# State-space chunk loop: the second half's silus in one row ahead of chunk 8, the folded block copied plainly first, chunk 0's low parts ahead of the last gate

## Chip, cores and metric

One core of one Trainium2 chip runs the whole kernel. The metric is the device time of one launch in microseconds (us), as the median of several runs. Engines are called TensorE (PE, and PEld for its weight loads), VectorE (DVE), ScalarE (ACT), GpSimd (POOL) and SyncE (SP).

## The reference, cut to what matters

Input `x` is 2 sequences of 1024 tokens of width 128. Four layers follow one another, each fed by a layer norm and added to the stream: attention, an eight-expert feed-forward layer, a state-space layer (Mamba-2 in its chunked form) and the expert layer again. The change touches the state-space layer alone:

```python
u = rmsnorm(x, norm_w);  zxbcdt = u @ in_proj_w.T
z, xBC, dt = split(zxbcdt)                 # 256, 512, 4 columns
conv = causal depthwise conv of xBC, 4 taps
xBC = silu(conv + conv_b)                  # xs (256), B (128), C (128)
dt = softplus(dt + dt_bias);  A = -exp(A_log)
y = ssd(xs * dt, dt * A, B, C) + D * xs    # chunked scan with decays exp(segment sums)
y = rmsnorm(y * silu(z), gnorm_w)
return res + y @ out_proj_w.T
```

## The kernel before

The kernel is written engine by engine: each engine has one fixed list of instructions, in an order set by hand, and waits on semaphores where it needs another engine's result. Nothing is reordered at run time, so an instruction that waits holds all that stand behind it on its engine. No DMA takes part in the stretch that changes, and SyncE and GpSimd's DMA queue have nothing to do there.

**Layout.** Channels lie on partitions and tokens along the free axis. `xbc` holds four blocks of 128 channels (j = 0 and 1 are xs, j = 2 is B, j = 3 is C, called OWN) for both sequences b. Each sequence is cut into halves h of 512 tokens. A block of 512 tokens is projected by TensorE into one PSUM bank, and ScalarE takes it from there. The list `projections` (L396) gives the order n: n = 0 to 7 are the four blocks of the first halves (h = 0), n = 8 to 15 are the eight gate blocks (z), and n = 16 to 23 are the four blocks of the second halves (h = 1). `early` (L399) is 16: the first 16 run before the chunk loop, the other 8 run inside it, in iterations i = 0 to 3, two in each, all through bank 3.

**Convolution.** For blocks 0 to 2 ScalarE copies the projection to `before_conv` (L1387) and makes the first tap (L1395); VectorE adds the other three taps (L1079); ScalarE then applies the silu in place (`activate`, L1401), once for each of the six units of a half. The block OWN is different: TensorE does its convolution itself, with four shifted products of a folded weight that accumulate in the bank (`project`, L1776), so ScalarE needs only one silu with a bias, straight from PSUM (L1382). Two semaphores are counted there: `m_fold` by the silu's end, and `m_zc` (the bank is free) by an increment behind a wait for that silu (L1384, L1385).

**Chunk loop.** The scan takes 16 chunks of 128 tokens, the two sequences in turn (chunk i is tile i // 2 of sequence i % 2), so chunks 0 to 7 use first halves and chunks 8 to 15 second halves. In iteration i:
- TensorE (`chunk_a`, L1807) waits for the activated blocks of that half (`m_xbc`, and `m_fold` for the block OWN), transposes them (L1816), multiplies the segment matrix in two parts, high (L1822, made by GpSimd at L725) and low (L1824, made by ScalarE in `low_segments`, four copies, L1410), and forms C against B (L1831). Then come a projection (i below 4), `chunk_b` of chunk i - 1 (L1853, L1857, L1863), a second projection, `before_chunk` (L1842) and `chunk_c` of chunk i - 3 (L1871, L1873).
- ScalarE copies B out (`b_tok`, L1435), takes the exponential of the segment sums (`decay`, L1440), makes the low parts of chunk i + 1 (L1410), in iterations 5 and 8 runs the three silus of the second half of sequence 0 or 1 (L1444 to L1447), then in iterations 0 to 3 takes two projections, makes first taps, and squares `yg` of chunk i - 1 (`ysq`, L1459).
- VectorE makes `y_before` of chunk i - 1 (L1121), then `cb` (L1103), `xd` (L1107) and `mix`, which is `decay` times `cb` (L1111), then, for chunk i - 1, the new state, `y_dx` and `yg` (L1141 to L1155), with one tap of a second-half unit in each of three places up to iteration 6 (L1083), and from iteration 3 on pieces of the output and of the next layer norm.
- GpSimd makes high parts, scaled inputs (`xdd`), old states and small powers.

ScalarE's functions come in tables: silu and exp need different ones, and a table load is put automatically ahead of an instruction whose function the loaded table lacks. Ahead of the loop, ScalarE runs `projected(0)` to `projected(15)` (L1413), the last being a gate (silu), waits for `m_bc`, makes the low parts of chunk 0 (L1427) and then takes the exponentials `grown` (L1428) and `decay` of chunk 0. `low_segments(0)` waits for `m_sp` at 18, which VectorE counts at L1035 when the low halves of the decays are written. TensorE's own list waits for `m_zc` at 16 (L1805) between the last projection of the early ones and chunk 0.

Of the kernel before, what the change touches and what calls it, by code (L numbers as in the profile page):

```python
# [10 lines left out]
ACT = mybir.ActivationFunctionType  # L11
# [3 lines left out]
BATCH, SEQ, D = 2, 1024, 128  # L15
TOK = BATCH * SEQ
TILES = TOK // P
BT = SEQ // P
# [19 lines left out]
CONV = XC + 2  # L38
# [5 lines left out]
HALF = 512  # L44
# [23 lines left out]
def bass_hybrid(nc, t, out, stage=9):  # L68

    ctx = ExitStack()  # L70
    with ctx:
        def sb(name, shape, dt=F32):
            return ctx.enter_context(nc.sbuf_tensor(name, shape, dt))
# [4 lines left out]
        def sem(name):  # L78
            return ctx.enter_context(nc.semaphore(name))
# [49 lines left out]
        conv_b = sb("conv_b", [P, CONV])  # L129
# [60 lines left out]
        xbc = sb("xbc", [P, CONV, TOK])  # L190
# [110 lines left out]
        m_zc = sem("m_zc")  # L301
# [17 lines left out]
        m_fold = sem("m_fold")  # L319
# [23 lines left out]
        def past(eng, semaphore, value):  # L343

            if not isinstance(value, int) or value > 0:
                eng.wait_ge(semaphore, value)
# [43 lines left out]
        def hs(f, e, i):  # L390
# [5 lines left out]
        projections = ([(0, b, j) for b in range(BATCH) for j in range(CONV)] +  # L396
                       [(h, b, CONV + j) for h in range(2) for b in range(BATCH) for j in range(XC)] +
                       [(1, b, j) for b in range(BATCH) for j in range(CONV)])
        early = len(projections) - BATCH * CONV  # L399


        OWN = CONV - 1
# [6 lines left out]
        def convolved(u):  # L409

            return u // (CONV * BATCH), u // CONV % BATCH, u % CONV

        def conv_out(u):
            h, b, c = convolved(u)
            return xbc[:, c, b * SEQ + h * HALF:b * SEQ + (h + 1) * HALF]

        def chunk_tile(i):

            return (i % 2) * BT + i // 2
# [811 lines left out]
        def _(act):  # L1231
# [116 lines left out]
            def state_space(kt):  # L1348
# [27 lines left out]
                def projected(n):  # L1376

                    h, b, j = projections[n]
                    act.wait_ge(m_zx, n + 1)
                    src = bank[n % 4] if n < early else bank[3]  # L1380
                    if j == OWN:
                        act.activation(xbc[:, j, b * SEQ + h * HALF:b * SEQ + (h + 1) * HALF], src, ACT.Silu,  # L1382
                                       bias=conv_b[:, j:j + 1]).then_inc(m_fold, 1)
                        act.wait_ge(m_fold, BATCH * h + b + 1)  # L1384
                        act.sem_inc(m_zc, 1)  # L1385
                    elif j < CONV:
                        act.activation(before_conv[:, j, b, TAPS - 1 + h * HALF:TAPS - 1 + (h + 1) * HALF], src, ACT.Copy).then_inc(m_zc, 1)  # L1387
                    else:
                        act.activation(gate[:, j - CONV, b * SEQ + h * HALF:b * SEQ + (h + 1) * HALF], src,
                                       ACT.Silu).then_inc(m_zc, 1)  # L1390

                def first_tap(u):
                    h, b, c = convolved(u)
                    act.wait_ge(m_zc, early * h + u % (CONV * BATCH) + 1)
                    act.activation(conv_out(u), before_conv[:, c, b, h * HALF:h * HALF + HALF], ACT.Copy,  # L1395
                                   scale=conv_w[:, c, 0:1]).then_inc(m_tap, 1)

                def activate(u):
                    c = convolved(u)[2]
                    act.wait_ge(m_conv, units.index(u) + 1)  # L1400
                    act.activation(conv_out(u), conv_out(u), ACT.Silu, bias=conv_b[:, c:c + 1]).then_inc(m_xbc, 1)  # L1401

                def low_segments(i):

                    T = chunk_tile(i)
                    if i == 0:
                        act.wait_ge(m_sp, 18)
                    past(act, m_df, i - 1)
                    for h in range(SHEADS):
                        ins = act.activation(seg[:, i % 2, 1, h, :], upto[:], ACT.Copy, scale=decay_parts[:, 1, T, h:h + 1].bitcast(F32))  # L1410
                    ins.then_inc(m_ub, 1)

                for n in range(early):  # L1413
                    projected(n)
                    if 1 <= n <= CONV * BATCH and n - 1 in units:
                        first_tap(n - 1)
                    if n == 1:
                        act.wait_ge(m_lt, 1)
                        act.activation(dtT[:], bank[4], ACT.Copy).then_inc(m_lc, 1)
                    if n == 2:  # L1420
                        act.wait_ge(m_dt, 2)
                        act.activation(sp_tmp[:, 1, :], sp_tmp[:, 5, :], ACT.Exp).then_inc(m_de, 1)
                    if 4 <= n < 4 + CONV * BATCH and n - 4 in units:
                        activate(n - 4)

                act.wait_ge(m_bc, 1)
                low_segments(0)  # L1427
                act.activation(grown[:].rearrange("p a t h -> p (a t h)"), bank[7][:, 0:2 * TILES * SHEADS], ACT.Exp).then_inc(m_E, 1)  # L1428
                for i in range(TILES + 1):
                    r = i % 2  # L1430
                    if i < TILES:

                        act.wait_ge(m_tp, i + 1)
                        past(act, m_s, i - 1)
                        act.activation(b_tok[:, r, :], bank[0][:, INNER:INNER + STATE], ACT.Copy).then_inc(m_B, 1)  # L1435

                        act.wait_ge(m_df, i + 1)
                        past(act, m_xdd, i - 1)
                        past(act, m_M, i - 1)
                        act.activation(decay[:, r, :, :].rearrange("p h n -> p (h n)"), bank[2], ACT.Exp).then_inc(m_L, 1)  # L1440
                        if i + 1 < TILES:
                            low_segments(i + 1)

                    if i in (5, BT):  # L1444
                        b = int(i == BT)
                        for u in range(CONV * BATCH + CONV * b, CONV * BATCH + CONV * b + OWN):
                            activate(u)  # L1447
                    if i < 4:
                        projected(early + 2 * i)
                        projected(early + 2 * i + 1)  # L1450
                    if i < BATCH * CONV:

                        for u in ((0, 1) if i == 0 else (i + 1,)):
                            if CONV * BATCH + u in units:
                                first_tap(CONV * BATCH + u)
                    if i >= 1:
                        act.wait_ge(m_yg, i)
                        past(act, m_o, i - 3)
                        act.activation(ysq[:, (i - 1) % 3, :, :], yg[:, (i - 1) % 3, :, :], ACT.Square).then_inc(m_sq, 1)  # L1459
# [3 lines left out]
            if stage >= 2:  # L1463
                state_space(2)
# [481 lines left out]
```

## Time and profile before

| what | value |
|---|---|
| median of 3 runs | 778.28 us (778.18 to 780.41) |
| the profiled execution's own time | 781.1 us |
| its span from first to last instruction | 779.0 us, mean granted TensorE clock 0.946 |
| busy over the span | PE 667.7, DVE 574.0, ACT 436.7, POOL 200.9 us |
| state-space projections and chunk loop | 534 to 664 us of the span: DVE 99.7, PE 107.8, ACT 81.2, POOL 60.4 us busy in these 130 us |

All views are of the one profiled execution. A row of the timeline gives the start, the length, the engine, the line, the operation, what is written and read, and how many like instructions it joins; in brackets stands how long the engine was idle before it, and who released it. The granted clock is given as a share of TensorE's full 2.4 GHz, so 0.50 is its lower level of 1.2 GHz.

### The profile page before, as it was taken

Reading aid. Unit: us, or ns where it says so; the run is one execution under the profiler, and the core shown is the slowest. Engines: PE = TensorE matmul, PEld = TensorE weight load, DVE = VectorE, ACT = ScalarE, POOL = GpSimd, SP = SyncE. Lnnn points to the kernel's source line nnn. Section 1 sums busy time; section 2 is a strip of 40 time slices with the busy share of each in tenths; the row PEclk is TensorE's granted clock in tenths of the full one; section 3 lists DMA queues with packets and bytes.
Section 4 is the critical chain, followed back from the end, with each engine's and each line's share of the span. In section 5 each row is a group of like instructions: output and inputs, shape, how many; then the busy total and the mean of one; then the engine's idle time right before and its main releaser. Section 6 shows DMA issues by size and latency. Waiting matters only on the chain.

```text
span 779.0 us, 13740 instructions
## 1 busy us (share of the span) xinstructions
PE 667.7 (86%) x5252; PEld 359.9 (46%) x5252; DVE 574.0 (74%) x1097; ACT 436.7 (56%) x845; POOL 200.9 (26%) x242
## 2 busy tenths in 40 slices
PE   5398999999999999999977888937778798887991
PEld 3143333333333333333323576724336687365781
DVE  3689999999999999999515963338666889795332
ACT  1134988888888888888973311215777653411210
POOL 4334300000000000000100461542134667145242
PEclk9699999999999999999996999977999999999896
DMA  4220232222333356530000113020000000012204
GB/s 125 46 36 2 30 76 51 49 52 52 54 56 56 56 75 77 58 49 14 3 1 0 32 52 96 29 76 2 0 0 1 2 1 1 1 42 66 74 31 125
DMA packets 43001, 32.13 MB, mean 41 GB/s; under 512 B 10476, under 2 KB 38168, under 8 KB 42936
## 3 DMA queue, kind: packets, MB, share of 16 engines
q1 hardware_dynamic: 38360, 25.53, 17.8%
q0 software_dynamic: 2368, 4.41, 1.6%
q10 hardware_dynamic: 2208, 1.31, 0.6%
q8 instruction: 42, 0.69, 0.4%
q14 instruction: 23, 0.19, 0.1%
HBM read 12.74 MB, written 9.86 MB: 29 GB/s over the span
## 4 chain that ended last, share of the span: by engine, by line
PE 50%; DVE 18%; issue 9%; ACT 8%; POOL 7%; DMA 5%; SPq 2%; ACTq 1%; POOLq 0%; DVEq 0%
PE obank L1581 16%; PE ebank L1565 8%; PE mbank L1542 7%; POOL y_dram L706 5%; DVE before L931 4%; PE tbank L1565 4%; DVE before L929 2%; DMA ks<-halves 2%; DVE xbc L1079 2%; ACT probs L1293 2%; PE mbank L1726 1%; DVE negmax L828 1%; PE mbank L1776 1%; ACT o_sb L1301 1%; PE mbank L1593 1%
## 5 line engine op out<-in xcount | busy, mean ns | idle before, releaser
L828 DVE TENSOR_REDUCE negmax<-mbank 128x2 f32<-128x1024 f32 x256 | 311.3, 1225 | 22.9 <-PE mbank L1542 21.2
L1293 ACT ACTIVATE probs<-ebank 128x512 f32<-128x512 f32 x325 | 185.6, 597 | 42.3 <-PE tbank L1565 18.2
L1581 PE MATMUL obank<-probs,values 128*32 128x256 f32 x2048 | 163.4, 391 | 7.1 <-ACT o_sb L1301 5.3
L1565 PE MATMUL ebank<-qs,ks 64*128 64x512 f32 x325 | 123.3, 496 | 0.2 <-ACT probs L1293 0.2
L1542 PE MATMUL mbank<-ks,qs 62*128 62x512 f32 x512 | 107.9, 406 | 16.0 <-DMA ks<-halves 14.1
L1293 ACT ACTIVATE probs<-tbank 128x512 f32<-128x512 f32 x170 | 101.5, 597 | 12.2 <-PE ebank L1565 6.4
L1581 PEld LDWEIGHTS obank<-probs,values 128*32 128x32 f32 x2048 | 40.8, 108 | 96.1 <-issue 56.4
L1565 PE MATMUL tbank<-qs,ks 64*128 64x512 f32 x170 | 84.4, 497 | 0.0
L1565 PEld LDWEIGHTS ebank<-qs,ks 64*128 64x128 f32 x325 | 45.6, 183 | 61.1 <-ACT probs L1293 52.0
L1542 PEld LDWEIGHTS mbank<-ks,qs 62*128 62x128 f32 x512 | 50.3, 187 | 29.0 <-issue 15.7
L670 POOL TENSOR_TENSOR x<-x,att 128x128 f32<-128x128 f32 x16 | 7.3, 457 | 212.1 <-DVE att L850 212.1
L1318 ACT ACTIVATE hidden<-mbank,b1T 128x320 f32<-128x320 f32 x28 | 14.8, 527 | 77.6 <-PE mbank L1726 77.6
L695 POOL DMA_INDIRECT sorted_dram<-xn,slot x32 | 40.3, 1259 | 65.7 <-DVE slot L916 58.4
L706 POOL DMA_INDIRECT y_dram<-y_sb,dest x42 | 39.4, 939 | 63.5 <-DVE y_sb L993 54.4
L1565 PEld LDWEIGHTS tbank<-qs,ks 64*128 64x128 f32 x170 | 31.1, 183 | 33.4 <-ACT probs L1293 29.2
L931 DVE TENSOR_SCALAR before<-prow,r 128x512 bf16<-128x512 f32 x96 | 39.2, 479 | 0.0
L1726 PE MATMUL mbank<-sortedT,w 128*128 128x320 f32 x112 | 36.0, 471 | 0.0
L1668 PE MATMUL obank<-w,hidden 128*128 128x128 f32 x256 | 33.5, 281 | 1.8 <-DVE y_sb L986 1.8
L1693 PEld LDWEIGHTS mbank<-onehot,before 128*128 128x128 bf16 x512 | 21.3, 96 | 27.6 <-DVE before L931 10.6
L1079 DVE SCALAR_TENSOR_TENSOR xbc<-before_conv,conv_w,xbc 128x512 f32<-128x512 f32 x36 | 29.9, 829 | 5.4 <-ACT xbc L1395 5.0
L1693 PE MATMUL mbank<-onehot,before 128*128 128x8 bf16 x512 | 24.8, 167 | 7.3 <-DVE before L929 4.2
L1668 PEld LDWEIGHTS obank<-w,hidden 128*128 128x128 f32 x256 | 30.1, 191 | 2.1 <-issue 2.1
(265 smaller groups left out, 1006.6 us busy)
## 6 DMA issues: line engine op xcount, KB each, us to landing
w<-in_L_ffn_W_dram SPq DMA_DIRECT2D x16, 256.0 KB, 4.4
qs<-halves SPq DMA_DIRECT2D x62, 64.0 KB
ks<-halves SPq DMA_DIRECT2D x62, 64.0 KB
sorted_dram<-zeros SPq DMA_DIRECT2D x2, 1120.0 KB, 12.3
y_dram<-y_sb SPq DMA_DIRECT2D x8, 256.0 KB, 2.7
gathered<-y_dram SPq DMA_DIRECT2D x8, 256.0 KB, 3.9
sorted_x<-sorted_dram SPq DMA_DIRECT2D x14, 129.0 KB, 2.4
x<-in_L_attn_a_x_dram SPq DMA_DIRECT2D x2, 512.0 KB, 5.5
```

The lines of the kernel that those rows point to most:

```text
L695: pool.indirect_dma_start(sorted_dram[f][:, :], bass.IndirectOffsetOnAxis(ap=slot[:, i:i + 1], axis=0), xn[:, i, :], None).then_inc(s_scat ...
L706: pool.indirect_dma_start(y_dram[f][:, :], bass.IndirectOffsetOnAxis(ap=dest[0:n, e, m:m + 1], axis=0), y_sb[0:n, yi % 2, m, :], None).the ...
L828: dve.tensor_reduce(negmax[:, p % 2, :, h, i], mbank[:, max_item(m) % 2, :].rearrange("p (u n) -> p u n", u=2), AX.X, ALU.max, negate=True ...
L931: ins = dve.tensor_scalar(before[:, n % RANK_RING, :], columns, pj, None, ALU.is_lt if g < j // 4 else ALU.is_le)
L1079: ins = dve.scalar_tensor_tensor(conv_out(u), before_conv[:, c, b, h * HALF + w:h * HALF + w + HALF], conv_w[:, c, w:w + 1], conv_out(u), ...
L1293: act.activation(probs[:, s % PROB_RING, e % 2, e % 4 // 2 * HALF:(e % 4 // 2 + 1) * HALF], bank_of(item), ACT.Exp, scale=ATT_SCALE).then_ ...
L1542: ins = pe.matmul(mbank[:, item % 2, u * HALF:(u + 1) * HALF], qs[k, slot, i * P:(i + 1) * P], ks[k, slot, h * HALF:(h + 1) * HALF], start ...
L1565: pe.matmul(bank_of(item), ks[k, slot, i * P:(i + 1) * P], qs[k, slot, h * HALF:(h + 1) * HALF], start=True, stop=True).then_inc(s_efill, 1)
L1581: ins = pe.matmul(bank[6][q:q + VCOLS, first:first + HALF // 2], values_flat[:, v:v + VCOLS], probs[:, s % PROB_RING, u, h * HALF + first: ...
L1668: ins = pe.matmul(bank[6][:, (i % 4) * D:(i % 4 + 1) * D], hidden[:, g % 2, c, (i % 4) * P:(i % 4 + 1) * P], w2[:, 0, c, :], start=(c == 0 ...
L1693: ins = pe.matmul(bank[g][:, i * EXPERTS:(i + 1) * EXPERTS], before[:, n % RANK_RING, i * P:(i + 1) * P], onehot[:, j, :], start=(j == 0 a ...
L1726: pe.matmul(bank[i][:, 0:CAP], w1[:, e, i * P:(i + 1) * P], sortedT[:, (e - 1) * CAP:e * CAP], start=True, stop=True).then_inc(s_h, 1)
```

## The change

In the second halves the block OWN is no longer activated when it leaves PSUM: it is copied with its bias added (function Identity), and this copy itself counts `m_zc`. The silu follows later, in place, by the new `activate_folded(b)`, which waits for that copy and counts `m_fold`. The silus of iteration 5 and of iteration 8 are gone from there; all eight of the second halves (for b = 0 the folded block and three units, then the same for b = 1) stand in iteration 7 behind the low parts of chunk 8. The first halves stay as they were. And the low parts of chunk 0 stand ahead of the last early projection (n = 15) instead of behind the wait for `m_bc`. The other engines' lists are unchanged.

```diff
@@ projected(n)
-                    if j == OWN:
+                    if j == OWN and h == 1:
+                        act.activation(xbc[:, j, b * SEQ + HALF:(b + 1) * SEQ], src, ACT.Identity,
+                                       bias=conv_b[:, j:j + 1]).then_inc(m_zc, 1)
+                    elif j == OWN:
                         act.activation(xbc[:, j, b * SEQ + h * HALF:b * SEQ + (h + 1) * HALF], src, ACT.Silu,
                                        bias=conv_b[:, j:j + 1]).then_inc(m_fold, 1)
                         act.wait_ge(m_fold, BATCH * h + b + 1)
@@ after activate(u)
+                def activate_folded(b):
+
+                    part = xbc[:, OWN, b * SEQ + HALF:(b + 1) * SEQ]
+                    act.wait_ge(m_zc, projections.index((1, b, OWN)) + 1)
+                    act.activation(part, part, ACT.Silu).then_inc(m_fold, 1)
+
@@ ahead of the chunk loop
                 for n in range(early):
+                    if n == early - 1:
+                        low_segments(0)
                     projected(n)
...
                 act.wait_ge(m_bc, 1)
-                low_segments(0)
                 act.activation(grown[:].rearrange("p a t h -> p (a t h)"), bank[7][:, 0:2 * TILES * SHEADS], ACT.Exp).then_inc(m_E, 1)
@@ in the chunk loop, behind low_segments(i + 1)
-                    if i in (5, BT):
-                        b = int(i == BT)
-                        for u in range(CONV * BATCH + CONV * b, CONV * BATCH + CONV * b + OWN):
-                            activate(u)
+                    if i == BT - 1:
+                        for b in range(BATCH):
+                            activate_folded(b)
+                            for u in range(CONV * BATCH + CONV * b, CONV * BATCH + CONV * b + OWN):
+                                activate(u)
```

## Rows read from the trace of the kernel before

**Rows 1.** Chain that ended last, 594 to 608 us: shares of the stretch by line.

```profile
by line: ACT L1440 18.3%; issue 17.0%; ACT decay L1440 12.1%; ACT xbc L1401 9.6%; ACT L1401 9.2%; ACT seg L1410 8.3%; DVE xbc L1079 7.9%; ACT b_tok L1435 5.5%; DVE y_dx L1149 3.7%; ACT xbc L1395 3.5%; DVE yg L1155 3.1%; DVE state L1141 2.4%
```

**Rows 2.** Groups of instructions, ScalarE, 561 to 627 us: busy, mean ns | idle before.

```profile
L1440 ACT ACT_TABLE_LOAD x4 | 5.1, 1283 | 0.1
L1382 ACT ACT_TABLE_LOAD x2 | 2.6, 1283 | 0.0
L1401 ACT ACT_TABLE_LOAD x2 | 2.6, 1283 | 0.0
```

**Rows 3.** Timeline, VectorE, chunks 12 and 13.

```profile
639.39 0.69 DVE L1111 TENSOR_TENSOR mix<-decay,cb 128x512 f32<-128x512 f32 x1
643.54 0.69 DVE L1111 TENSOR_TENSOR mix<-decay,cb 128x512 f32<-128x512 f32 x1
```

**Rows 4.** Timeline, ScalarE, VectorE and TensorE, up to chunk 0.

```profile
530.52 1.65 ACT L1371 ACTIVATE gate<-x,shift,norms 128x128 f32<-128x128 f32 x4 [16.61 <-DVE shift L1055]
...
558.27 2.04 ACT L1389 ACTIVATE gate<-mbank 128x512 f32<-128x512 f32 x4
560.97 0.60 ACT L1389 ACTIVATE gate<-mbank 128x512 f32<-128x512 f32 x1 [0.66 <-PE mbank L1781]
561.72 1.28 ACT L1410 ACTIVATE seg<-upto,decay_parts 128x128 fp32r<-128x128 f32 x4
...
553.70 0.23 DVE L1035 TENSOR_TENSOR decay_parts<-log_decay,decay_parts 128x64 fp32r<-128x64 f32 x1
...
563.05 0.50 PE L1824 MATMUL mbank<-seg,after_r 128*128 128x512 f32 x1 [0.29 <-ACT seg L1410]
```

**Rows 5.** Timeline, ScalarE and VectorE, around chunk 2.

```profile
576.00 0.69 ACT L1382 ACTIVATE xbc<-mbank,conv_b 128x512 f32<-128x512 f32 x1 [2.49 <-PE mbank L1776]
...
577.44 0.40 ACT L1459 ACTIVATE ysq<-yg 128x256 f32<-128x256 f32 x1
...
579.31 0.60 ACT L1440 ACTIVATE decay<-mbank 128x512 f32<-128x512 f32 x1
...
579.94 0.69 DVE L1111 TENSOR_TENSOR mix<-decay,cb 128x512 f32<-128x512 f32 x1 [1.48 <-ACT decay L1440]
```

**Rows 6.** Timeline, VectorE, chunk 4.

```profile
594.93 0.41 DVE L1107 TENSOR_TENSOR xd<-mbank,dt 128x256 f32<-128x256 f32 x1
596.19 0.69 DVE L1111 TENSOR_TENSOR mix<-decay,cb 128x512 f32<-128x512 f32 x1 [0.84 <-ACT decay L1440]
```

**Rows 7.** Timeline, VectorE, chunk 6.

```profile
607.27 0.41 DVE L1107 TENSOR_TENSOR xd<-mbank,dt 128x256 f32<-128x256 f32 x1
607.75 1.01 DVE L1111 TENSOR_TENSOR mix<-decay,cb 128x512 f32<-128x512 f32 x1
```

**Rows 8.** Timeline, ScalarE and VectorE, silus of iteration 5 and chunks 7 to 10.

```profile
602.78 1.95 ACT L1401 ACTIVATE xbc<-xbc,conv_b 128x512 f32<-128x512 f32 x3
...
612.09 1.27 ACT L1410 ACTIVATE seg<-upto,decay_parts 128x128 fp32r<-128x128 f32 x4
...
618.86 0.77 DVE L1111 TENSOR_TENSOR mix<-decay,cb 128x512 f32<-128x512 f32 x1
620.95 0.42 DVE L1155 TENSOR_TENSOR yg<-y_dx,gate 128x256 f32<-128x256 f32 x1
...
626.14 0.69 DVE L1111 TENSOR_TENSOR mix<-decay,cb 128x512 f32<-128x512 f32 x1 [0.37 <-ACT decay L1440]
...
630.68 1.54 DVE L1111 TENSOR_TENSOR mix<-decay,cb 128x512 f32<-128x512 f32 x1
```

**Rows 9.** Timeline, GpSimd, high parts of chunk 11.

```profile
630.63 1.04 POOL L725 TENSOR_TENSOR seg<-upto,decay_parts 128x512 fp32r<-128x512 f32 x1
```

**Rows 10.** Windows of TensorE: busy us (instructions), granted clock, DMA share, GB/s.

```profile
583.00:586.00 3.00, 2.48 (x9) 0.50 0.00 0
601.20:603.50 2.30, 2.25 (x16) 1.00 0.01 4
613.10:617.10 4.00, 3.96 (x16) 0.57 0.00 0
```

## The prediction

> **What bounds the kernel now.** I read the page's busy times first, then the chain of waits over the chunk loop, then each engine's timeline around the eight instructions that change. No engine is busy throughout the loop, so a change there is worth what it moves on the chain. Around iteration 5 that chain runs mostly through ScalarE: two table loads (listed under L1401 and L1440), three silus and the exponentials lead it [rows 1]. From 561 to 627 us there are eight loads of 1283 ns under these three lines [rows 2]. The change keeps two of the eight and removes six: both of L1382, three of L1440, one of L1401. But a chain names only the last to arrive. So for each removed load I ask how long VectorE's product `mix`, which needs ScalarE's `decay`, really stood still for it. That is the bracket on a `mix` row. From chunk 12 on nothing of the change is left, and `mix` follows `mix` by 643.54 - 639.39 = 4.15 us [rows 3]; I use that as the undisturbed pitch.
>
> **A, low parts ahead of the last gate.** Four copies (1.28 us) move, with their wait for `m_sp`. The wait is met: VectorE wrote the low halves at 553.70 + 0.23 = 553.93, and ScalarE comes free at 558.27 + 2.04 = 560.31 [rows 4]. There it idles 0.66 us for TensorE's last projection, and the copies now use that time. The table load to exp began at the low parts' end, 561.72 + 1.28 = 563.00. Now the copies end at 560.31 + 1.28 = 561.59 and the gate, 0.60 us long, at 562.19; the load behind it comes 0.8 us earlier, or 1.0 if neighbours overlap by 0.1, as the silus of iteration 5 do [rows 8]. Queued behind the later gate is TensorE's wait for the sixteenth bank, so chunk 0's transposes start about 0.5 us later. The low-part product lacked its input for 0.29 us [rows 4] and no longer does, so it ends some 0.2 us later, just when the exponential wants it. Bounds: 1.0 with all overlaps, 0.4 if this product, 0.50 us long in the row, takes nearly twice that. I take 0.8. Nothing takes it back up to chunk 2, since ScalarE's copies and first taps free the bank and feed VectorE all that way.
>
> **B, chunk 2.** The silu of the folded block is now a copy with a bias. Its own table load costs nothing before: ScalarE idles 2.49 us for TensorE's folded product afterwards [rows 5]. What counts is the load back to exp, which stands between `ysq` at 577.44 and `decay` at 579.31: 1.28 us. `mix` waited 1.48 us for that `decay` [rows 5], so all of it is gained. The silu also made ScalarE wait for its own end: from its start to `ysq` are 577.44 - 576.00 = 1.44 us for it and a tap, while instructions of this size follow each other by (1.95 - 0.69) / 2 = 0.63 us where nothing waits between [rows 5, 8]. Two are 1.26, another 0.2 us. The price of Identity from PSUM with a bias isn't in the trace at this size: the silu with the same operands took 0.69, and four Identity instructions of a quarter of the width took 1.65 together, 0.41 each [rows 4, 5]; between these ends it is 0.2 us either way, of which I take none. B is 1.5 us, bounds 1.28 and 1.6. The next to be late is VectorE's run of taps, which moves along.
>
> **C, chunk 4.** The same load goes from under `decay` of chunk 4. `mix` waited 0.84 us for it [rows 6]. Then `xd` is next: it ends at 595.34, and `mix` could start there, or 0.07 later, the distance at chunk 6 [rows 7]. So of 1.28 only 0.78 to 0.85 arrives; I take 0.8.
>
> **D, iteration 5.** Two loads and three silus go, 4.5 us of ScalarE, and the chain promises as much. But VectorE is full there: `xd` of chunk 6 starts at 607.27 and ends at 607.68, `mix` starts at 607.75 without a bracket [rows 7]. The three taps per iteration cover ScalarE's detour. I take 0.1, the distance between the two being 0.07 (bounds 0 and 0.1).
>
> **E, the batch in iteration 7 and what goes from iteration 8.** The low parts of chunk 8 end at 612.09 + 1.27 = 613.36 [rows 8]. Then one load (614.64), and eight silus at 0.63 and an overlap of 0.06 at the end: 619.7. The first four free TensorE at about 617.2, and it came to chunk 8 no earlier than that before, at the end of a slow stretch (613.1 to 617.1, granted clock 0.57) [rows 10]; the wait for `m_xbc` there costs nothing, and the covering work is that stretch. Behind the batch on ScalarE stand `ysq` of chunk 6, `b_tok` and `decay` of chunk 8 with the load back to exp; from `ysq` to `decay` took 1.87 with such a load [rows 5]. `decay` starts near 621.5 and ends 0.6 later, so `mix` of chunk 8 starts at 622.1 instead of 618.86 [rows 8]: 3.2 us lost. But iteration 8 is now bare. `yg` starts 620.95 - 618.86 = 2.09 us after `mix` and takes 0.42, `ysq` to `decay` without a load is 0.59, `decay` 0.60: 3.7 us, so `mix` of chunk 9 starts near 625.8, before 626.14 (0.3 gained). Chunk 9 to 10 took 4.54 with TensorE still partly slow; at 4.15 another 0.4 comes. E is a gain of 0.7, bounds 0.3 (the 4.54 stays) and 1.1 (chunk 10 to 11, whose `mix` took 1.54 in place of 0.69, loses its excess too) [rows 3, 8].
>
> **Sum.** 0.8 + 1.5 + 0.8 + 0.1 + 0.7 = 3.9 us, bounds 2.8 and 4.7. Behind the loop all work moves along unchanged. The profiled execution took 781.1 us, so it would take 777.2; that execution was 2.8 above the median of 778.28, against which it is 774.4, bounds 775.5 and 773.6.
>
> On the loads a page speaks otherwise. By the rows a load is 1283 ns with 0.1 us of idle time over four of them ahead of it [rows 2], the whole price. The Trainium skill, ScalarE: Activation LUTs, section "What ACT_TABLE_LOAD costs", puts a drain of about 1380 ns beside it, 2.66 us for a switch; this trace does not show that drain, and if it were hidden B would give, by that page's figure, an estimated 1.4 us more, 773.0.
>
> **The rivals.**
> *Mostly given back.* A slow stretch of TensorE lands on new work. The granted clock fell to 0.50 in 583 to 586 and to 0.57 in 613.1 to 617.1; the later one took 4.00 us for the 16 matmuls that 601.2 to 603.5 did in 2.30 [rows 10]. With shifted idle times such a stretch may fall on the folded product ahead of chunk 4, or on chunks 9 and 10: 1.7 us, which from the low bound of 775.5 gives 777.2. For it: chunk 9 now starts after a longer wait. Against: TensorE idles less around chunk 2. It decides from about 2 us of gain lost, so the low bound is needed as well.
> *More than the sum.* The slow stretch of 583 to 586 goes: 2.48 us of busy PE at half speed, up to 1.2 us on top of the best case, 772.4. Or a load holds ScalarE longer than its row says; against that, `mix` of chunk 2 waited 1.48 us in all, only 0.2 more than the load [rows 5].
> *Identity draws loads.* If a load stood ahead of each copy, B's and C's loads would stay: 3.9 - 2.1 = 1.8, 776.5. Against it: four Identity instructions ran between exponentials and copies at 530.52, 0.41 us each, with nothing between them [rows 4].
> *Slower: VectorE and GpSimd fall into step.* `mix` takes 0.69 us when alone, and 1.54 at chunk 10, where GpSimd's high parts started 0.05 us earlier [rows 8, 9], 0.85 more. The batch shifts `decay` against GpSimd from chunk 8 on. If all eight `mix` from 8 to 15 are caught, 8 x 0.85 = 6.8 us come on top: 781.2. It is slower than before from 3.9 / 0.85, five of eight. Against it: the two pitches from that row to chunk 12 took 639.39 - 630.68 = 8.71 us for 8.30, so only 0.4 of the 0.85 arrived [rows 3, 8]; at 0.4 all eight cost 3.2, and 777.6. The Trainium skill, SBUF — State Buffer, section "SBUF: two separate sides", says of this pair that whichever starts first holds the shared port for the whole instruction and the other blocks; the 1.54 us row agrees.
>
> **How the numbers follow.** A measurement of this kernel can tell about 0.3% from no change, 2.3 us: faster is below 775.9, slower above 780.6. The forecast, 774.4 within its bounds, has 0.62; more than the sum 0.09, of it 0.01 for dearer loads; mostly given back 0.16 (a quarter of it still faster); loads at Identity 0.03; falling into step 0.10 (0.07 above 780.6, 0.03 about 777.6). Faster is 0.62 + 0.09 + 0.04 = 0.75, the same 0.12 + 0.03 + 0.03 = 0.18, slower 0.07. The range runs from the best case, 772.4, to 777.6, where the mild rivals end; outside are the slower case and little else.
>
> **What would show it.** In the new profile: of the eight loads of [rows 2] two, both around the batch; the load ahead of `grown` some 0.8 us earlier; no bracket for `decay` at `mix` of chunks 2 and 4; in chunk 6 `mix` still right behind `xd`; eight silus in one row of 5 us; from the end of chunk 8's low parts to its `mix` 8.7 us instead of 5.5; `mix` 8 to 9 in 3.7 us instead of 7.3. It is wrong if chunks 5 to 7 come faster (then D was ScalarE's work), if chunk 8 to 9 takes over 5 us, or if `mix` grows beyond 1 us in chunks 11 to 15.

## The result, and the profile after

The change makes the kernel faster: **772.06 us** (median of 5 runs, 771.43 to 773.39) against 778.28 (777.24 to 781.96 in 5 runs beside them), a ratio of 0.991 [0.988, 0.994]. That is 2.3 us below the forecast and 0.3 below the lower end of its range.

| profiled execution | before | after |
|---|---|---|
| its own time, us | 781.1 | 771.4 |
| its span, us | 779.0 | 769.4 |
| from the start of the row of four gates (L1389, L1392 after) to `mix` of chunk 15, us | 93.59 | 88.01 |

The spans differ by 9.6 us, the stretch of the change by 5.58. Of the other 4.0, 0.7 lie ahead of it and 3.3 behind. One piece of these is a row of products of the second expert layer, 7.23 us in the one profile and 4.57 in the other, where the change edits nothing; the last section comes back to it. So the loop alone is read here, by the distance from one chunk's `mix` to the next. Distances that changed by 0.15 or less are left out (together they are -0.06).

| us | gates to mix 0 | 1 to 2 | 2 to 3 | 3 to 4 | 7 to 8 | 8 to 9 | 9 to 10 | 10 to 11 | gates to mix 15 |
|---|---|---|---|---|---|---|---|---|---|
| before | 7.00 | 7.83 | 6.75 | 9.50 | 5.33 | 7.28 | 4.54 | 4.55 | 93.59 |
| after | 6.49 | 6.18 | 6.43 | 8.43 | 8.38 | 3.45 | 3.63 | 4.15 | 88.01 |
| gained | 0.51 | 1.65 | 0.32 | 1.07 | -3.05 | 3.83 | 0.91 | 0.40 | 5.58 |

The distances around chunk 8 rest on three rows of `mix` not shown so far, those of chunks 7 and 11 before and, below them, that of chunk 7 after:

```profile
613.53 1.18 DVE L1111 TENSOR_TENSOR mix<-decay,cb 128x512 f32<-128x512 f32 x1
635.23 0.69 DVE L1111 TENSOR_TENSOR mix<-decay,cb 128x512 f32<-128x512 f32 x1
```

```profile
609.34 1.17 DVE L1111 TENSOR_TENSOR mix<-decay,cb 128x512 f32<-128x512 f32 x1
```

The chain of waits after, in the stretch from chunk 5's `mix` to chunk 6's (shares by line; the last `mix` is counted whole though the window ends in it, so they add up to more than 100%); it answers to [rows 1]:

```profile
by line: DVE xbc L1079 41.7%; DVE mix L1111 28.4%; issue 8.7%; DVE y_dx L1149 8.7%; DVE yg L1155 7.1%; DVE y_before L1121 5.6%; DVE state L1141 5.6%; DVE cb L1103 3.3%; DVE x L1168 1.1%; DVE xd L1107 1.0%; DVE ysum L1160 0.9%; DVEq L346 0.8
```

Where ScalarE's loads and silus led, VectorE's taps lead now, and the distance from chunk 5 to 6 stayed (6.10, now 5.95). Removing what the chain names had moved the chain to the next engine, as term D said.

ScalarE's table loads after, 555 to 625 us, against [rows 2] (L1438 is the one under `grown`, which the kernel before has as well, outside the eight):

```profile
L1438 ACT ACT_TABLE_LOAD x1 | 1.3, 1283 | 0.0
L1410 ACT ACT_TABLE_LOAD x1 | 1.3, 1283 | 0.0
L1450 ACT ACT_TABLE_LOAD x1 | 1.3, 1283 | 0.0
```

The timeline after, of ScalarE, VectorE and TensorE, in order of time (start, length, as in [rows 4 to 8]):

```profile
557.57 2.04 ACT L1392 ACTIVATE gate<-mbank 128x512 f32<-128x512 f32 x4
559.47 1.28 ACT L1419 ACTIVATE seg<-upto,decay_parts 128x128 fp32r<-128x128 f32 x4
560.64 0.60 ACT L1392 ACTIVATE gate<-mbank 128x512 f32<-128x512 f32 x1
561.26 1.28 ACT L1438 ACT_TABLE_LOAD   x1
...
562.85 0.63 PE L1842 MATMUL mbank<-xbc 128*128 128x128 f32 x2
563.09 0.60 ACT L1450 ACTIVATE decay<-mbank 128x512 f32<-128x512 f32 x1
563.52 0.29 DVE L1103 TENSOR_TENSOR cb<-mbank,upto 128x128 f32<-128x128 f32 x1 [6.61 <-PE mbank L1842]
563.73 0.42 DVE L1107 TENSOR_TENSOR xd<-mbank,dt 128x256 f32<-128x256 f32 x1
564.06 0.68 DVE L1111 TENSOR_TENSOR mix<-decay,cb 128x512 f32<-128x512 f32 x1
...
574.87 0.69 ACT L1382 ACTIVATE xbc<-mbank,conv_b 128x512 f32<-128x512 f32 x1 [3.79 <-PE mbank L1787]
576.07 0.40 ACT L1470 ACTIVATE ysq<-yg 128x256 f32<-128x256 f32 x1
576.53 0.59 ACT L1450 ACTIVATE decay<-mbank 128x512 f32<-128x512 f32 x1
577.16 0.69 DVE L1111 TENSOR_TENSOR mix<-decay,cb 128x512 f32<-128x512 f32 x1
...
603.09 0.41 DVE L1107 TENSOR_TENSOR xd<-mbank,dt 128x256 f32<-128x256 f32 x1
603.42 1.16 DVE L1111 TENSOR_TENSOR mix<-decay,cb 128x512 f32<-128x512 f32 x1
...
607.90 1.27 ACT L1419 ACTIVATE seg<-upto,decay_parts 128x128 fp32r<-128x128 f32 x4
609.19 1.28 ACT L1410 ACT_TABLE_LOAD   x1
610.49 0.63 ACT L1410 ACTIVATE xbc<-xbc 128x512 f32<-128x512 f32 x1
...
613.38 1.94 ACT L1404 ACTIVATE xbc<-xbc,conv_b 128x512 f32<-128x512 f32 x3
615.79 1.28 ACT L1450 ACT_TABLE_LOAD   x1
617.72 0.69 DVE L1111 TENSOR_TENSOR mix<-decay,cb 128x512 f32<-128x512 f32 x1 [1.49 <-ACT decay L1450]
621.17 0.69 DVE L1111 TENSOR_TENSOR mix<-decay,cb 128x512 f32<-128x512 f32 x1
624.80 0.68 DVE L1111 TENSOR_TENSOR mix<-decay,cb 128x512 f32<-128x512 f32 x1
628.95 0.69 DVE L1111 TENSOR_TENSOR mix<-decay,cb 128x512 f32<-128x512 f32 x1
```

Nothing stands ahead of the copy at 574.87: Identity drew no load. `decay` of chunk 2 follows `ysq` by 0.46 us instead of 1.87 [rows 5], and `mix` has lost its bracket. In chunk 6 `mix` still stands right behind `xd`, as in [rows 7]. The batch runs from the load at 609.19 to 615.32, and `mix` of chunk 8 comes 8.55 us after the end of the low parts (609.17), where 8.7 was forecast.

Windows of TensorE after (busy us, instructions, granted clock, DMA share, GB/s):

```profile
558.50:564.00 5.50, 5.22 (x14) 0.50 0.00 0
579.00:585.00 6.00, 4.62 (x26) 1.00 0.01 3
609.00:612.60 3.60, 3.60 (x14) 0.54 0.00 0
618.00:628.00 10.00, 8.93 (x66) 1.00 0.01 2
```

Against [rows 10], the half clock around chunk 3 is gone (second row); the one ahead of chunk 8 is still there (third row), now beside the row of silus; and through chunks 9 and 10 the clock is full. What it was there in the kernel before, the window around chunk 9 shows:

```profile
623.40:627.10 3.70, 3.70 (x19) 0.56 0.00 0
```

So two questions are open: what each part gives by itself, and how much of the gain is TensorE's clock.

### The profile page after: what moved, and what is told of

Same layout as the page of the kernel before. It is cut to its first block, busy times and chain, and to the rows that moved or that the text cites. A ratio compares the mean times of both kernels' runs of the same rounds, so it can differ in the third digit from the quotient of the medians.

```text
span 769.4 us, 13733 instructions
## 1 busy us (share of the span) xinstructions
PE 660.2 (86%) x5252; PEld 355.4 (46%) x5252; DVE 573.4 (75%) x1097; ACT 429.0 (56%) x841; POOL 199.0 (26%) x242
## 4 chain that ended last, share of the span: by engine, by line
PE 48%; DVE 20%; issue 9%; ACT 7%; POOL 7%; DMA 6%; SPq 2%; ACTq 1%; POOLq 0%; DVEq 0%
PE obank L1592 16%; PE ebank L1576 8%; PE mbank L1553 7%; POOL y_dram L706 5%; DVE before L931 4%; PE tbank L1576 4%; DMA ks<-halves 2%; DVE before L929 2%; DVE xbc L1079 2%; ACT probs L1293 2%; DVE negmax L828 1%; PE mbank L1787 1%; PE mbank L1737 1%; ACT o_sb L1301 1%; PE mbank L1604 1%
## 5 line engine op out<-in xcount | busy, mean ns | idle before, releaser
L1737 PE MATMUL mbank<-sortedT,w 128*128 128x320 f32 x112 | 33.4, 444 | 0.0
```

The lines of the kernel that those rows point to most:

```text
L1737: pe.matmul(bank[i][:, 0:CAP], w1[:, e, i * P:(i + 1) * P], sortedT[:, (e - 1) * CAP:e * CAP], start=True, stop=True).then_inc(s_h, 1)
```

## The experiments

All times are medians; ratios are against the kernel before on the same chip, and can differ a little from the quotient of two medians. "Loop" is the distance from the row of four gates to `mix` of chunk 15, 93.59 us before and 88.01 after. The distances come from one profiled execution each, which need not be a typical one.

### The parts one by one

**Only the low parts moved.** The edit in the kernel before:

```diff
                 for n in range(early):
+                    if n == early - 1:
+                        low_segments(0)
                     projected(n)
...
                 act.wait_ge(m_bc, 1)
-                low_segments(0)
```

> Only the low parts of chunk 0 move ahead of the last gate. Measure: the loop, from the start of the row of four gates to the start of the last mix (93.59 us before, 88.01 after). Theory, parts add: 0.4 to 0.5 us less, about 93.1, all of it gained by chunk 1, since the slow TensorE stretch there goes on longer. Rival, the move was worth the forecast 0.8 and something else in the changed kernel took it back: 92.8 or less. Time: within 0.1% of before.

Measured: ratio 0.996 [0.993, 0.999], loop 91.33. `mix` 0 comes at 6.49, exactly as after: A is 0.51. The loop has 2.26 in all, mostly because `mix` 7 to 8 fell from 5.33 to 3.87: the slow stretch of TensorE ahead of chunk 8 stood at 604 to 607 in this profile, where it made chunk 6 0.21 late, which chunk 7 gave back. Another 0.32 came at chunk 3, whose slow stretch is gone too. No part of this edit acts on those chunks directly, and this is the first hint that such stretches cost time and that they move from profile to profile.

**Only the plain copy**, its silu ahead of the units where those already stood:

```diff
                     if i in (5, BT):
                         b = int(i == BT)
+                        activate_folded(b)
                         for u in range(CONV * BATCH + CONV * b, CONV * BATCH + CONV * b + OWN):
```

(and the hunk of the diff that makes the copy.)

> Only the plain copy of the folded block; its silus run with the units' silus in iterations 5 and 8, where those stood before. Theory: chunk 2 comes 1.6 us earlier, chunk 4 about 1 us more, chunk 3 some 0.3 by a TensorE clock that stays up; iteration 5 pays about 0.5 for a fourth silu that VectorE no longer covers, iteration 8 another 0.55: the loop takes 93.59 - 3.0 + 1.05 = 91.6 us, about 2 us less. Rival, VectorE covers iteration 5 fully: 91.1. Rival, the copies gain only because the batch is gone from iteration 5: 93 or more.

Measured: ratio 0.997 [0.994, 1.000], loop 90.02. Chunk 2 takes 6.18 and chunk 4 8.43, the same as after: 1.65 and 1.07 less. The fourth silu in iteration 5 makes chunk 6 0.54 late (6.64 for 6.10), where `mix` now waits for `decay`:

```profile
606.47 0.69 DVE L1111 TENSOR_TENSOR mix<-decay,cb 128x512 f32<-128x512 f32 x1 [0.61 <-ACT decay L1449]
```

VectorE covered ScalarE's detour with almost nothing to spare. But chunk 7 came 0.33 sooner behind it (5.45 for 5.78), so one silu more, 0.6 us long, cost 0.21 over both. Again 7 to 8 took 3.88, without its slow stretch, which is most of what the loop did better than expected.

**Only the row of silus**, with the folded block as before:

```diff
-                    if i in (5, BT):
-                        b = int(i == BT)
-                        for u in range(CONV * BATCH + CONV * b, CONV * BATCH + CONV * b + OWN):
-                            activate(u)
+                    if i == BT - 1:
+                        for b in range(BATCH):
+                            for u in range(CONV * BATCH + CONV * b, CONV * BATCH + CONV * b + OWN):
+                                activate(u)
```

> Only the batch: six silus (the folded block keeps its silu at the projection) in iteration 7 instead of three in 5 and three in 8. Theory: mix of chunk 8 comes 1.9 us later against chunk 7 than before (5.3 becomes 7.2), but chunks 8 to 9 take 3.5 instead of 7.3, 9 to 10 3.6 instead of 4.5 and 10 to 11 4.15 instead of 4.55; iteration 5 gives 0.1. The loop takes 93.59 - 3.3 = 90.3 us. Rival, the forecast's own E (chunks 9 and 10 at the late pitch of 4.15): 1.8 us less with two silus fewer, 91.8.

Measured: ratio 0.995 [0.993, 0.998], loop 90.32. The distances from 7 on are 7.34, 3.45, 3.63, 4.15, against 5.33, 7.28, 4.54, 4.55: the row alone brings 3.13 us from chunk 8 on. The prediction gave E 0.7, for a row longer by the two folded silus.

**The change without the move of the low parts** (`low_segments(0)` back behind the wait for `m_bc`):

```diff
-                    if n == early - 1:
-                        low_segments(0)
...
                 act.wait_ge(m_bc, 1)
+                low_segments(0)
```

> The changed kernel without the move of the low parts. Theory, parts add: the loop takes 88.01 + 0.45 = 88.5 us. Rival, the move is worth 0.8 or more once the rest is faster: 88.8 or more. Time: 0.5 to 1 us slower than the changed kernel, about 0.993 of before.

Measured: 773.25, ratio 0.992 [0.989, 0.994], loop 88.49: the loop is 0.48 above that of the change, which is A once more. Here 7 to 8 took 8.38 too, although the clock was full all the way from chunk 1 to chunk 8.

The three parts alone shorten the loop by 2.26, 3.57 and 3.27 us, 9.10 together, where the change has 5.58. Most of the excess is 7 to 8, which lost its slow stretch in two of these profiles (1.46 and 1.45); in the change the row of silus stands there, and the stretch beside it costs nothing.

### What the slow stretches cost

In the kernel before, TensorE idles in each of the chunks 4 to 6 for `y_before`, and ahead of chunk 9 for a silu. Its timeline there:

```profile
601.25 0.71 PE L1857 MATMUL ebank<-ident,y_before 128*128 128x128 f32 x4 [1.69 <-DVE y_before L1121]
607.21 0.71 PE L1857 MATMUL ebank<-ident,y_before 128*128 128x128 f32 x4 [1.69 <-DVE y_before L1121]
613.14 0.84 PE L1857 MATMUL ebank<-ident,y_before 128*128 128x128 f32 x4 [1.69 <-DVE y_before L1121]
...
623.37 0.52 PE L1816 MATMUL mbank<-ident,xbc 128*128 128x128 f32 x3 [2.10 <-ACT xbc L1401]
```

Behind the third wait and behind the last one the half clock began. The waits do not bring it every time: in the runs with only the copy, and without the move of the low parts, TensorE waits 1.04, 1.69 and 1.69 us for chunks 4, 5 and 6, as in the changed kernel, and no slow stretch follows up to chunk 8. If these idles make it nonetheless, unread products in them take it away without touching anything else. The kernel before, with three such products in each 1.69 us wait:

```diff
                     if c > 0:
+                        if i in (4, 5, 6):
+                            for _ in range(3):
+                                pe.matmul(bank[4][:, 2 * P:4 * P], ident[:], winT[:, 0:2 * P], start=True, stop=True,
+                                          skip_group_check=True)
                         pe.wait_ge(m_yb, i - 1)
```

> The kernel before, with three TensorE products that nobody reads in each of the 1.69 us waits of chunks 4, 5 and 6 for y_before. Theory (the slow TensorE stretch around 613 to 617 follows those idle times, lies on the chain and hides part of what the batch costs): the granted clock stays up there, chunk 7 to 8 takes 3.9 us instead of 5.33, the loop 92.1 us instead of 93.6, and the time falls by about 1.4 us as far as most runs of the kernel before have that stretch; by less if only some have. Rival (the stretch is off the chain, or comes from elsewhere): 7 to 8 stays at 5.3.

Measured: **ratio 0.9964 [0.994, 0.998]**, 2.8 us (the medians, 777.19 and 779.43, differ by 2.2), for work that nobody reads. VectorE's timeline from chunk 7, TensorE's filled wait, and TensorE's windows:

```profile
611.53 1.56 PE L1857 MATMUL ebank<-winT,ident 128*128 128x256 f32 x6
613.29 0.71 PE L1861 MATMUL ebank<-ident,y_before 128*128 128x128 f32 x4 [0.20 <-DVE y_before L1121]
613.68 1.18 DVE L1111 TENSOR_TENSOR mix<-decay,cb 128x512 f32<-128x512 f32 x1
617.56 1.36 DVE L1111 TENSOR_TENSOR mix<-decay,cb 128x512 f32<-128x512 f32 x1
624.97 0.69 DVE L1111 TENSOR_TENSOR mix<-decay,cb 128x512 f32<-128x512 f32 x1 [0.92 <-ACT decay L1440]
628.43 0.69 DVE L1111 TENSOR_TENSOR mix<-decay,cb 128x512 f32<-128x512 f32 x1
632.60 0.69 DVE L1111 TENSOR_TENSOR mix<-decay,cb 128x512 f32<-128x512 f32 x1
```

```profile
613.60:617.60 4.00, 4.00 (x33) 1.00 0.00 0
621.00:628.00 7.00, 5.78 (x46) 1.00 0.01 2
```

Up to chunk 7 nothing moved; then 7 to 8 takes 3.88 instead of 5.33, 9 to 10 3.46 instead of 4.54, 10 to 11 4.17 instead of 4.55 (8 to 9 7.41, 0.13 more). The loop is 90.83, 2.76 less, as much as the ratio gives for the whole kernel. Since the stretches come and go, one profile could have lost them by chance; against that stand the 12 runs of this kernel and 28 of the one before, from which the ratio is taken, and that of the eleven profiles here without these products nine have a slow stretch between the first of the three waits and chunk 8, of the three with them none. So both slow stretches lay on the chain: 1.45 us at chunk 8 and 1.3 over chunks 9 to 11. The 1.54 us of `mix` at chunk 10 [rows 8] went with them: that collision with GpSimd is gone as well, as if it had followed from them.

The same products in the changed kernel:

> The same products in the changed kernel. Theory: the clock stays up, but chunk 8 waits for ScalarE's row of silus, so 7 to 8 stays at 8.38 and the loop at 88.0 us; the time is that of the changed kernel. Against the kernel above the changed kernel is then worth 4.1 us of loop, near the forecast, not 5.6. Rival (the slow stretch counted in the changed kernel too): 7 to 8 at 7.5 or less.

Measured: 772.71, ratio 0.993 [0.991, 0.996], loop 88.00; the change has 88.01. The clock ahead of chunk 8 is now full:

```profile
609.20:613.00 3.80, 2.47 (x16) 1.00 0.00 0
```

and yet 7 to 8 takes 8.37, as with the half clock: ScalarE's row of silus is longer than the slow stretch and covers it. So with full clock from chunk 7 on in both kernels, the change is worth 90.83 - 88.00 = **2.83 us** in the loop, and the other 2.75 of its 5.58 are slow TensorE that is off the chain. (The slow stretch around chunk 3 is still in the kernel before with filled waits; 0.32 of the 2.83 is that.)

**Only the wait ahead of chunk 9 filled**, in the kernel before:

```diff
                     past(pe, m_B, i)
+                    if i == BT + 1:
+                        for _ in range(14):
+                            pe.matmul(bank[0][:, 3 * P:4 * P], ident[:], winT[:, 0:P], start=True, stop=True)
                     pe.wait_ge(m_xbc, units_done(c // (BT // 2), b))
```

> The kernel before, and 14 small TensorE products that nobody reads, put where TensorE waits 2.1 us for chunk 9's silus. Measure: distances of mix. Theory (the slow TensorE stretch that follows that wait is what made chunks 9 to 10 late): the granted clock stays up in chunks 9 and 10, and 9 to 10 takes 4.0 us or less instead of 4.54; 10 to 11 may stay at 4.55, where mix meets GpSimd's high parts. Rival (the late silus themselves shift the order, whatever the clock): 9 to 10 stays at 4.5.

Measured: 778.52 in one run, loop 92.85. The products took longer than the wait, so chunk 9 came 0.84 late:

```profile
621.09 3.29 PE L1814 MATMUL mbank<-winT,ident 128*128 128x128 f32 x28
```

Behind them 9 to 10 took 3.45 and 10 to 11 4.16, at a full clock (window 624 to 629), with the stretch ahead of chunk 8 still slow (5.32). So filling that one wait was enough for the second stretch, and so was filling the earlier ones, though the wait for the silus was then 2.44 us. It looks as if it needed both; one profile of each is not enough to show it. After the change the wait is gone by itself, since all silus are done by then. The time of this run says nothing, with gain and delay of the same size.

**The half clock at chunk 0.** In the changed kernel, five products in the 2.9 us wait ahead of the last early projection:

```diff
                 for n in range(3, early):
+                    if n == early - 1:
+                        warm(5)
                     project(n)
```

(`warm` multiplies `winT` into unused columns of bank 5.)

> The changed kernel with five unread TensorE products in its 2.9 us wait ahead of the last early projection. Theory (the move of the low parts gave 0.5 and not the forecast 0.8 because TensorE runs at half clock from there through chunk 0): the clock stays up, chunk 0 comes 0.3 to 0.6 us earlier (mix of chunk 0 at 5.9 to 6.2 us after the gates instead of 6.49). Rival (the table load and the gate bound chunk 0): 6.4 or more.

Measured: 773.78, ratio 0.993 [0.990, 0.995]. `mix` 0 comes at 5.95 instead of 6.49, at full clock, but this profile, of an execution of 777.74 us, has a second slow stretch ahead of chunk 8 beside one at 608.5 to 612, and 7 to 8 took 8.92: the loop is 87.95, as without the edit. TensorE's windows:

```profile
563.00:569.00 6.00, 3.61 (x15) 1.00 0.00 0
618.50:622.50 4.00, 4.00 (x20) 0.57 0.00 2
```

That the gain went exactly there is what one profile shows. It need not: in the last run below, with the other waits filled and the silus split too, `mix` 0 came at 5.95 again and no slow stretch followed.

### The pitch behind the batch

`mix` 8 to 9 and 9 to 10 took 3.45 and 3.63, where the prediction put 3.7 and the late pitch, 4.15. A theory was that 4.15 is VectorE's, with the pieces of the normalised output (`tile_normalised`) that begin in iteration 10. The changed kernel with all of these behind the loop:

```diff
-                    if 10 <= i:
+                    if i == TILES:
+                        for j in range(TILES - 10):
+                            tile_normalised(j)
+                    if TILES <= i:
                         tile_normalised(i - 10)
```

> The changed kernel, with the write of the normalised tiles (L1189) kept out of the chunk loop and made up behind it. Theory (the pitch of 4.15 us that the forecast took for chunks 9 to 11 belongs to chunks with that write on VectorE): all pitches from chunk 9 to 15 are about 3.6 us, so the loop to the last mix takes 88.0 - 5 x 0.5 = 85.4 us. Rival (3.45 and 3.63 are a transient after the batch, and 4.15 is set by the chain of yg, ysq, decay): chunks 11 to 15 stay at 4.15 or over 4.0. The tail behind the loop becomes longer by some 2 us either way.

Measured: 770.54 in one run, loop 87.53. **This theory fell.** The distances from 8 on are 3.44, 3.63, 4.00, 4.31, 3.68, 4.00, 4.32: the last five have a mean of 4.06, not 3.6. GpSimd comes next, and `mix` meets its high parts. VectorE's and GpSimd's timeline:

```profile
628.13 1.03 POOL L725 TENSOR_TENSOR seg<-upto,decay_parts 128x512 fp32r<-128x512 f32 x1
628.16 1.55 DVE L1111 TENSOR_TENSOR mix<-decay,cb 128x512 f32<-128x512 f32 x1
```

This comes again at chunk 14 (1.55 us), and each time the distance behind it is the long one, 4.31 and 4.32. So with VectorE relieved the mean pitch is nearly the same, and a part of it is GpSimd's. The short distances seem to belong to the first chunks behind a long wait at full clock (9 to 10 took 3.45 and 3.46 in the kernel before with the one or the other wait filled). What sets 3.45 exactly was not taken apart.

### Could the silus stand better?

At full clock the batch itself loses: 7 to 8 costs 4.49 more, and the three distances behind it give back 3.96, -0.17 and 0.02 (the kernel before and the one after, both with filled waits). About 1.0 of the 4.49 are the two folded silus (8.38 against 7.34 with only the row), so a row of six would by this estimate come out 0.4 ahead. Two placements in the changed kernel:

```diff
-                    if i == BT - 1:
-                        for b in range(BATCH):
-                            activate_folded(b)
-                            for u in range(CONV * BATCH + CONV * b, CONV * BATCH + CONV * b + OWN):
-                                activate(u)
+                    if i in (5, 7):
+                        b = int(i == 7)
+                        activate_folded(b)
+                        for u in range(CONV * BATCH + CONV * b, CONV * BATCH + CONV * b + OWN):
+                            activate(u)
```

> The changed kernel with the row cut in two: the four silus of sequence 0 in iteration 5, the four of sequence 1 in iteration 7, two table loads more. Theory (VectorE covers nearly all of iteration 5, while everything in iteration 7's row is on the chain): 5 to 7 costs 0.2 us more, 7 to 8 falls from 8.38 to 5.9, the loop takes 85.8 us, about 2.2 less than the changed kernel. Rival (the row was covered in part by the slow TensorE stretch of 609 to 613, and its end or VectorE holds chunk 8): 7 to 8 no less than 7 us, the loop 87 or more.

Measured: 771.83, ratio 0.992 [0.989, 0.995], loop 86.22. 7 to 8 is 6.32 instead of 8.38, and 5 to 6 is 6.64 with the fourth silu again (0.69 more than the change, of which 6 to 7 gives back 0.47).

The same with `(6, 7)`:

> The same with sequence 0's silus in iteration 6, where ScalarE idles 3.7 us ahead of ysq, and sequence 1's in 7. Theory: the load and four silus (3.8 us) fit that idle time, and the load back to exp just fits ahead of chunk 7's mix: 6 to 7 costs 0 to 0.2, 7 to 8 falls to 5.9, the loop takes 85.6 us. Rival: decay of chunk 7 comes a load (1.28) late and 6 to 7 takes 7 us, the loop 86.8.

Measured: 771.42, ratio 0.991 [0.988, 0.994], loop 87.09. 7 to 8 is 7.32, not 6.3: chunk 7's `decay` stands behind one load and chunk 8's behind two more, so ScalarE is the chain. Its timeline:

```profile
608.53 1.28 ACT L1450 ACT_TABLE_LOAD   x1
...
611.61 1.28 ACT L1410 ACT_TABLE_LOAD   x1
...
615.86 1.28 ACT L1450 ACT_TABLE_LOAD   x1
```

Last, the silus in iterations 5 and 7 with the products of both filled waits:

> All that the runs so far point to: the changed kernel with the silus split over iterations 5 and 7, and the unread products of both kernels above. Theory: loop of split_5_7 (86.2 us) less 0.3 to 0.6 at chunk 0 and 0.2 at chunk 8: 85.6 us, time 770 or a little under. Rival (products in the waits delay VectorE's chain): 86.2 or more.

Measured: 773.44, ratio 0.992 [0.989, 0.995], loop **85.24**, the shortest, with no slow stretch in it. Yet the whole time is not below that of the changed kernel with its filled waits, 772.71 on the same chip. The loop's 2.8 us are as large as what the expert layers move by themselves. That any of these three is faster than the change is not shown.

## Why the prediction was right on some parts and wrong on the sum

- **B and C held in reason, a little short in size.** Forecast 1.5 and 0.8, with bounds up to 1.6 and 0.85, measured 1.65 and 1.07, in the change and in the copy alone. 0.14 of C appears without the copy too (9.36 in the runs with only the low parts, only the row, or only chunk 9's wait filled), so 0.93 is the copy's; `mix` now starts 0.33 us after `xd` starts (591.69 and 592.02), less than the 0.41 that `xd` lasts. At chunk 2 the load was worth at least what its row says, at chunk 4 only what the next operand left of it. The Trainium skill, ScalarE: Activation LUTs, section "What ACT_TABLE_LOAD costs", adds a drain of about 1380 ns. The trace does not agree that it was paid here: from `ysq` to `decay` of chunk 2 ScalarE took 1.87 us with the load and 0.46 without it, 1.41 less, which is the load of 1.28 and 0.13 more.
- **D held in reason**, VectorE being full: 0.15 at chunk 6 where 0 to 0.1 was forecast, and 0.14 of it was lost again at chunk 7. That one silu more makes chunk 6 0.54 late shows how close it was.
- **A was too high**, 0.51 for 0.8, inside its bounds of 0.4 to 1.0. Its ScalarE half was right: the load came 3.69 us after the start of the gates instead of 4.74. But TensorE was still at half clock in the product of C with B (0.63 us for 0.38 at full clock in the kernel before), and `cb` and `xd` on VectorE, not `decay`, are what `mix` 0 waits for: `decay` ended at 563.69 and `mix` started at 564.06. With the clock up it came 0.54 earlier. That the later gate prolonged the half clock is not shown: it lasted as long, some 7 us, in the runs with only the row and with only chunk 9's wait filled, where the gate stands as before and `mix` 0 came at 7.05 and 7.04.
- **The step that failed is the size of E**: 0.7 forecast, 2.09 measured (-3.05 + 3.83 + 0.91 + 0.40). The delay at chunk 8 was right, 3.05 for 3.2. What was priced too low is what follows: chunk 8 to 9 was put at 3.7 and took 3.45; chunk 9 to 10 was put at the late pitch, 4.15, and took 3.63; and chunk 10 to 11, put at no gain with 0.4 in the bounds, gave 0.40. The slow stretch through chunks 9 and 10 stood in that sum as a remainder of 0.4. In the kernel before it held 1.08 us of 9 to 10 and 0.38 of 10 to 11, as the filled waits show, and all of it is gone after the change, where TensorE no longer waits for chunk 9's silus.
- **What the sum never asked** is why the delay at chunk 8 is no more than 3.05. It was right because the time of chunk 8 before was read from a row that already held a slow stretch of 1.45 us; the prediction named that stretch as cover for the wait on `m_xbc`, not as time on the chain that the row of silus would take in. Without both stretches E, row of eight and all, is a small loss: (3.88 - 8.37) + (7.41 - 3.45) + (3.46 - 3.63) + (4.17 - 4.15) = -0.68. So the gain of E is the clock's, of which the prediction had 0.4.
- **The rivals.** "More than the sum" was the right direction with only one of its stretches, 583 to 586, which did go and gave 0.32 at chunk 3, not 1.2. Of "mostly given back" there was one small instance, the half clock that at chunk 0 took a part of A. VectorE and GpSimd did not fall into step (`mix` 0.68 to 0.69 from chunk 8 to 15); Identity drew no load.
- **The account.** The loop's 5.58 is 1.7 above the sum of 3.9: E 1.4, chunk 3 0.3, C 0.3 and B 0.15 more, A 0.3 less, and some 0.2 less over the distances of chunks 1, 6 and 7. The medians differ by 6.2; the remaining 0.6 lies outside the loop, within the scatter of the runs, and is not explained.

## What to carry to other kernels

Before pricing a delay or a gain beside a stretch of low granted clock, ask what the stretch itself costs the chain: fill the idle time ahead of it with unread products, and the difference over several runs is its price. Work put in one row on another engine can win by covering such a stretch and by taking away the wait that makes the next one, though at full clock it loses, here 0.68 us. And a table load that a product really waits for is worth its row, up to where the next operand comes, while one in an engine's detour beside a full engine is worth next to nothing (0.15 and -0.14 here), whatever share of the chain it has.

## What the runs showed of the hardware that was not expected

- **Short idles can be followed by the lower clock.** In the kernel before, three waits of 1.69 us, and one of 2.10 behind them, were followed by some 4 us at 0.56 to 0.57 of the clock; with waits filled, the same stretches ran at 1.00, and the kernel was 2.8 us faster by the ratio. Not every such wait is followed so: nine of eleven profiles without filled waits show a stretch there. The Trainium skill, TensorE: Matmul & The Clock Gate, section "A second HAM failure mode: psum-queue depth-cycling", tells of a kernel whose short idles between groups of products make the clock swing and cost throughput; these runs agree, with 1.45 us of the loop for one such stretch.
- **The stretches move.** With the low parts moved at chunk 0 the one of chunk 8 stood at 604 to 607, without that move in the changed kernel there was none at 7 to 8, and with products at chunk 0 there was a second one, at 618.5 to 622.5. A gain read from one profile may be such a move.
- **The first row of products of an expert layer** (128x320, 16 in the trace) took 4.57 us or about 7.3 with the same code. In the second expert layer it was 7.23 before and 4.57 after; in the first, 4.57 in the changed kernel with its filled waits and 7.28 in the one that has split silus as well. This is the clock again: the granted clock over these rows was 0.62 where they took 7.2 us, and 1.00 where they took 4.6. No edit here touches these layers. Such steps of 2.7 us outside the change are why the versions above are told apart by their loops.
